# Moving the softmax division of a cross-attention loop from VectorE to GpSimd

## The chip, the cores and the metric

One Trainium2 chip, all 8 cores. Each core runs the same program on 4 of the 32 batch entries and exchanges nothing with the others. The metric is the device time of the slowest core, in microseconds (us). Each core has five engines with an instruction queue of their own: TensorE (PE; its weight loads are PEld), VectorE (DVE), ScalarE (ACT), GpSimd (POOL) and SyncE (SP, which here only issues DMAs). An engine works its queue off in order; engines wait for one another through semaphores.

## What is computed

Two layers, of 56 query tokens of width 256 against 1500 context tokens of width 128, for each batch entry. The second layer holds the code that is changed:

```
# layer 0: one wide head, gate, RMS norm
mem  = ctx @ W_mem.T
attn = softmax(x @ mem.T / 16)
c    = attn @ mem
x    = rmsnorm(x + sigmoid([x, c] @ W_gate.T + b) * c) * norm_w
# layer 1: 16 heads of 64, masked cross attention, then feed-forward
q    = layernorm(x) @ Wq / 8 ;  k, v = split(ctx @ Wkv)
sim  = where(mask, q @ k.T, -big)
p    = softmax(sim)                  # the division in here is what moves
x    = x + tanh(g1) * ((p @ v) @ Wo)
x    = x + tanh(g2) * (gelu(layernorm(x) @ W1) @ W2)
```

The mask is true only for the trailing, padded keys, at most 375 of the 1500. The kernel looks at the mask and takes a path that handles the last 375 keys alone when that is enough (it is for these inputs), and a general path otherwise.

## The kernel before

A core's 4 batch entries are two halves (h = 0, 1) of J = 2 entries. Layer 0 works on a half at a time: `scores0`, `probs0_T`, `contexts0`, `gate_rows`, `contexts0_T`, `projections0` on TensorE, and `fuse`, `hat`, `rms` on VectorE. `queries1` and `absorb` then make the queries of layer 1, already multiplied by the key weights, so that scores are taken against the context itself.

Layer 1's attention goes over 28 tiles (`TILES`), each of 128 rows (16 heads x 56 tokens of an entry is 896 rows, 7 tiles) by 375 keys. For tile n:

- TensorE `score_tile(n)`: three matmuls (L921 to L923, high and low parts of the operands) into one of two PSUM banks.
- VectorE `masked(n)` (L639): adds the mask, keeps the negated maximum, writes the tile into slot n % 8 of `sc`, which lies in `ctxT`.
- ScalarE `exp_tile(n)` (L409): exponential in place, with the row sums.
- VectorE `reciprocal(n)` (L645) of the sums, and `normalise(n)` (L650): the tile times the reciprocals, in place.
- TensorE `probs_T(n)` (L932): three transposes into PSUM.
- ScalarE `probs_hi(n)` (L416) and VectorE `probs_lo(n)` (L656): the transposed tile split into a high and a low part.
- TensorE `attend(u)` (L945 to L947): once a group of 3 or 2 tiles is there, the product with the context; ScalarE `outputs_in(u)` (L421) evicts it.

Each engine runs its own written-out loop, `fast()`, over n from -4 to 27. In step n TensorE does `score_tile(n + 4)`, then `probs_T(n + 1)`, then an `attend` if one is due, then work of the other layers that is tied to certain steps: in step -1 `contexts0(1, 2)`, in step 1 `gate_rows(1)` (L863), `contexts0_T(1)` (L867, L870) and `projections0(1)` (L875, L876), in step 3 `rows1(1)` (L880), in steps 4 and 5 `queries1(1, k)` (L894). VectorE does in step n `reciprocal(n + 2)`, `normalise(n + 2)`, `probs_lo(n)`, then extras (`contexts0_T_in(1)`, L586, in step 1; `fuse(1)`, from L592 on, in step 2; `hat(1)`, L610, in step 3; `queries_lo`, L632, in steps 8 and 12), then `masked(n + 4)`. ScalarE does `probs_hi(n)`, extras, `exp_tile(n + 3)`, `outputs_in`. In its step -1 the extra is `values_hi(1)` (L356), a rounding of the context of the second half, ahead of `exp_tile(2)`; in step 2 it is `gate(1)` (L374).

GpSimd has little to do: `context_lo(h)` (L281) and `values_lo(h)` (L287) subtract rounded copies from the context for each half, `stats(h)` (L295 to L303) and `stats2(h)` (L308, L310) make inverse square roots of variances of [128 x 1] columns. Its order in the kernel before is `context_lo(0)`, `values_lo(0)`, `stats(0)`, `context_lo(1)`, `values_lo(1)`, a branch on the flag that says whether the general path is needed, `stats(1)`, `stats2(0)`, `stats2(1)`. `values_lo(1)` waits for ScalarE's `values_hi(1)`.

All DMAs of this path are issued by SyncE; nothing in the change touches them.

Of the kernel before, what the change touches and what calls it, by code (L numbers as in the profile page):

```python
# [17 lines left out]
def xattn_kernel(nc, xt_wmem, gate_w, rows, ctxt_in, ctx_in, mask, wq_in_d, wkt_in_d, wv_in_d, wo_in_d, w1_in_d,  # L18
# [3 lines left out]
    ALU, ACT, AX = mybir.AluOpType, mybir.ActivationFunctionType, mybir.AxisListType  # L22
# [19 lines left out]
    TILES = NB * QT  # L42
# [4 lines left out]
    RING = 8  # L47
    LEAD = 4
# [5 lines left out]
    with ExitStack() as stack:  # L54
        def sb(name, shape, dt=fp32):
            return stack.enter_context(nc.sbuf_tensor(name, shape, dt))
# [6 lines left out]
        def sem(name):  # L63
            return stack.enter_context(nc.semaphore(name))
# [31 lines left out]
        sc = ctxT_flat[:, 0:RING * CH].rearrange("p (r m) -> p r m", r=RING)  # L96
# [50 lines left out]
        rsum = sb("rsum", [128, TILES])  # L147
# [37 lines left out]
            sem(n) for n in ("pe_hatT", "v_lnT", "a_lnT", "pe_q", "a_qT", "pe_a", "a_q", "v_q")]  # L185
        a_cT, p_cT, a_cn, p_cn, a_mask, a_gate = [
            sem(n) for n in ("a_cT", "p_cT", "a_cn", "p_cn", "a_mask", "a_gate")]
        pe_s, v_s, a_exp, v_rs, v_prob = [sem(n) for n in ("pe_s", "v_s", "a_exp", "v_rs", "v_prob")]
        pe_pT, a_pT, v_pT, pe_o, a_o = [sem(n) for n in ("pe_pT", "a_pT", "v_pT", "pe_o", "a_o")]
        pe_v, a_v, pe_att, v_x2, v_bns2, v_bn2 = [  # L190
            sem(n) for n in ("pe_v", "a_v", "pe_att", "v_x2", "v_bns2", "v_bn2")]
# [8 lines left out]
        def is_general(eng):  # L200

            eng.wait_ge(v_slow, 1)
            return eng.value_load(slow_row[0:1, 0:1], min_val=0, max_val=1)

        def last_keys(x):
            return x[:, :, LAST - ODD:M]
# [58 lines left out]
        @block.gpsimd  # L265
        def _(pool):
            g = nc.gpsimd
            g.memset(ident[:, :], 0.0).then_inc(p_step, 1)
            pool.wait_ge(p_step, 1)
            g.affine_select(out=ident[:, :], in_=ident[:, :], compare_op=ALU.not_equal, fill=1.0, base=0,  # L270
                            pattern=[[-1, 128]], channel_multiplier=1).then_inc(p_const, 1)
            g.memset(neg_half[:, :], -0.5)
            g.memset(ones[:, :], 1.0)
            g.memset(bias_neg[:, :], NEG).then_inc(p_const, 1)
            g.memset(vT[:, :, :, :, S:SP], 0.0).then_inc(p_pad, 1)

            def context_lo(h):

                b = slice(J * h, J * h + J)
                pool.wait_ge(a_cT, h + 1)  # L280
                g.tensor_tensor(cT_lo[:, b, :], last_keys(ctxT[:, b, :]), cT_hi[:, b, :].bitcast(fp32),  # L281
                                ALU.subtract).then_inc(p_cT, 1)

            def values_lo(h):
                b = slice(J * h, J * h + J)
                pool.wait_ge(a_cn, h + 1)
                g.tensor_tensor(cn_lo[0:KP, b, :, :], ctx[0:KP, b, NT - KT:NT, :],  # L287
                                cn_hi[0:KP, b, :, :].bitcast(fp32), ALU.subtract).then_inc(p_cn, 1)

            def stats(h):  # L290


                w, u, r2, v, rstd = [small[:, h, k:k + 1] for k in range(5)]
                pool.wait_ge(a_ssq, h + 1)
                g.tensor_scalar(w, ssq[:, h:h + 1], EPS1 / D, EPS1 * EPS0, ALU.mult, ALU.add).then_inc(p_w, 1)  # L295
                pool.wait_ge(p_w, 4 * h + 1)
                pool.wait_ge(v_bn, h + 1)
                g.tensor_tensor(u, w, mv[:, h, 1:2], ALU.add).then_inc(p_w, 1)
                pool.wait_ge(p_w, 4 * h + 2)
                g.tensor_tensor(r2, u, neg_half[:, :], ALU.pow).then_inc(p_r2, 1)  # L300
                g.tensor_scalar(v, ssq[:, h:h + 1], 1.0 / D, EPS0, ALU.mult, ALU.add).then_inc(p_w, 2)
                pool.wait_ge(p_w, 4 * h + 4)
                g.tensor_tensor(rstd, v, neg_half[:, :], ALU.pow).then_inc(p_rstd, 1)  # L303

            def stats2(h):
                u, r3 = [small[:, h, k:k + 1] for k in (5, 6)]
                pool.wait_ge(v_bn2, h + 1)
                g.tensor_scalar(u, mv[:, HALVES + h, 1:2], EPS1, None, ALU.add).then_inc(p_step, 1)  # L308
                pool.wait_ge(p_step, 2 + h)
                g.tensor_tensor(r3, u, neg_half[:, :], ALU.pow).then_inc(p_r3, 1)  # L310

            def general_inputs():

                for b in range(NB):
                    if b:
                        pool.wait_ge(a_o, QT * b)
                    pool.dma_start(ctxT[:, 0, :], ctxt_in[b]).then_inc(g_in, 16)
                    pool.wait_ge(g_in, 32 * b + 16)
                    pool.dma_start(mask_u8.rearrange("p b m -> p (b m)"),
                                   bass.AP(mask.tensor, mask.offset + b * M, [[0, 128], [1, M]])).then_inc(g_in, 16)  # L320
                    pool.wait_ge(g_in, 32 * b + 32)
                    g.tensor_scalar(mbias.rearrange("p b m -> p (b m)"), mask_u8.rearrange("p b m -> p (b m)"),
                                    1.0, -NEG, ALU.subtract, ALU.mult).then_inc(g_bias, 1)
                    if b == 0:
                        stats(1)
                    if b == J:
                        stats2(0)

            context_lo(0)
            values_lo(0)  # L330
            stats(0)
            context_lo(1)
            values_lo(1)
            general = is_general(nc.gpsimd)
            with pool.If(general == 0):
                stats(1)
                stats2(0)
                stats2(1)
            with pool.Else():
                pool.wait_ge(pe_s0, 3 * HALVES)  # L340
                pool.wait_ge(a_mask, 1)
                general_inputs()
                stats2(1)
# [197 lines left out]
        def _(dve):  # L541
            v = nc.vector
# [100 lines left out]
            def reciprocal(n):  # L643
                dve.wait_ge(a_exp, n + 1)
                v.reciprocal(rsum[:, n:n + 1], sums[:, n:n + 1]).then_inc(v_rs, 1)  # L645

            def normalise(n):
                p = sc[:, n % RING, :]
                dve.wait_ge(v_rs, n + 1)
                v.tensor_scalar(p, p, rsum[:, n:n + 1], None, ALU.mult).then_inc(v_prob, 1)  # L650

            def probs_lo(n):
                u = next(u for end, u in ENDS.items() if n <= end)
                cols = slice(128 * (n - FIRST[u]), 128 * (n - FIRST[u]) + 128)
                dve.wait_ge(a_pT, n + 1)
                v.tensor_tensor(pT_lo[0:KP, u % 2, :, cols], transposed(n), pT_hi[0:KP, u % 2, :, cols].bitcast(fp32),  # L656
                                ALU.subtract).then_inc(v_pT, 1)
# [46 lines left out]
            def fast():  # L704
                dve.wait_ge(a_mask, 1)
                for n in range(-LEAD, TILES):
                    if 0 <= n + LEAD - 2 < TILES:
                        reciprocal(n + LEAD - 2)
                        normalise(n + LEAD - 2)
                    if n >= 0:  # L710
                        probs_lo(n)
                    if n == 0:
                        contexts0_in(1)
                    elif n == 1:
                        contexts0_T_in(1)
                    elif n == 2:
                        fuse(1)
                    elif n == 3:
                        hat(1)
                        rms(1)  # L720
                        rows_in(1)
                    elif n == 8:
                        queries_lo(1, 0)
                    elif n == 12:
                        queries_lo(1, 1)
                    elif n == 23:
                        residual(0)
                    elif n == 24:
                        hat2(0)
                    elif n == 25:  # L730
                        rows2_in(0)
                    if n + LEAD < TILES:
                        masked(n + LEAD)
# [51 lines left out]
            with dve.If(general == 0):  # L785
                fast()
                last_stage()
# [6 lines left out]
        def _(pe):  # L794
# [128 lines left out]
                mm(bank, q_lo[:, b, cols], cT_hi[:, b, :], start=False, stop=True).then_inc(pe_s, 1)  # L923

            def probs_T(n):
                pe.wait_ge(v_prob, n + 1)
                if n >= TB:
                    pe.wait_ge(v_pT, n - TB + 1)
                else:
                    pe.wait_ge(v_q, 4)  # L930
                for t in range(KT):
                    ins = tr(ps[0:KP, TBANK + n % TB, t * 128:(t + 1) * 128],  # L932
                             sc[:, n % RING, t * KP:(t + 1) * KP], ident[:, :])
                ins.then_inc(pe_pT, 1)
# [256 lines left out]
```

## Time and profile before

| | |
|---|---|
| median of 3 runs | 129.31 us (127.86 to 130.67) |
| the profiled execution: its own time | 128.75 us |
| its span, first to last instruction, slowest core (core 2) | 126.8 us |
| spans of the 8 cores | 123.4 to 126.8 us |
| busy in the span: PE / DVE / ACT / POOL | 110.0 / 68.7 / 59.5 / 13.5 us |

The profile follows core 2 unless a core is named. 1.95 us of the profiled execution's own time lie outside the span. Start times are microseconds from the start of the span. The attention loop runs from about 42 us to 104 us; before it stand the loads and the first half of layer 0, behind it the feed-forward of both halves.

### The profile page before, as it was taken

To read this page: it belongs to the slowest core of one execution; us is meant where nothing else is said; L and a number is where in the kernel's file an instruction comes from. 1 tells how busy PE (TensorE), PEld (TensorE's weight loads), DVE (VectorE), ACT (ScalarE), POOL (GpSimd) and SP (SyncE) were. 2 spreads that over 40 slices of the span, in tenths; PEclk is the share of its full clock that TensorE was granted. 3 is DMA by queue.
4 is the path that set the end of the run, shared out by engine and by line. 5 is a ranking of instruction groups with operands and counts; after the bars stand their busy time and mean duration, and the time that the engine had idled before them with its cause. 6 is when DMAs were issued, how large, how long until landed. Compare 5 with 4: busy or idle time off the path is not lost.

```text
span 126.8 us, 2194 instructions; the slowest of 8 cores (123.4 to 126.8 us)
## 1 busy us (share of the span) xinstructions
PE 110.0 (87%) x792; PEld 91.4 (72%) x792; DVE 68.7 (54%) x206; ACT 59.5 (47%) x148; POOL 13.5 (11%) x28
## 2 busy tenths in 40 slices
PE   6747989629899999979998999999999999998940
PEld 6511378302699886969997999999997988978920
DVE  0602444061708799989579899967779500141010
ACT  0000790520396484546697787759377323502100
POOL 3000325022310060130000000000002000020000
PEclk9975699995999999999999999999999999999995
DMA  4999987999999500000071000000000000001010
GB/s 119 192 286 312 349 236 151 329 265 373 355 341 329 204 18 0 0 0 5 0 258 72 0 5 0 0 3 0 5 0 0 0 0 5 0 3 44 10 43 6
DMA packets 4752, 13.70 MB, mean 108 GB/s; under 512 B 892, under 2 KB 2688, under 8 KB 4352
## 3 DMA queue, kind: packets, MB, share of 16 engines
q1 hardware_dynamic: 4736, 13.50, 34.0%
q8 instruction: 8, 0.13, 0.5%
q14 instruction: 8, 0.07, 0.2%
HBM read 13.24 MB, written 0.26 MB: 106 GB/s over the span
## 4 chain that ended last, share of the span: by engine, by line
PE 49%; DVE 19%; DMA 16%; SPq 6%; issue 4%; ACT 3%; DVEq 0%; ACTq 0%
DMA ctxT<-in_ctxt 16%; PE ps L985 6%; PE ps L894 6%; PE ps L993 5%; SPq L221 5%; PE ps L969 4%; PE ps L932 4%; DVE ctxT L639 4%; PE ps L945 3%; DVE q_lo L632 3%; DVE ctxT L650 3%; PE ps L961 3%; PE ps L946 3%; PE ps L947 3%; PE ps L824 3%
## 5 line engine op out<-in xcount | busy, mean ns | idle before, releaser
L409 ACT ACTIVATE ctxT<-ctxT,cmin 128x375 f32<-128x375 f32 x28 | 17.0, 607 | 4.7 <-DVE cmin L639 4.3
L656 DVE TENSOR_TENSOR pT_lo<-ps,pT_hi 125x384 fp32r<-125x384 f32 x28 | 15.5, 553 | 5.1 <-ACT pT_hi L416 4.8
L824 PE MATMUL ps<-ctxT,q0T 128*64 128x500 f32 x24 | 10.1, 973 | 6.9 <-DMA ctxT<-in_ctxt 6.9
L639 DVE CUSTOM_DVE_ANT_0 ctxT<-ps,mbias 128x375 f32<-128x375 f32 x28 | 15.0, 539 | 1.3 <-PE ps L923 0.9
L416 ACT ACTIVATE pT_hi<-ps 125x384 fp32r<-125x384 f32 x28 | 13.6, 485 | 3.0 <-PE ps L932 3.0
L932 PE MATMUL ps<-ident,ctxT 128*125 128x128 f32 x84 | 13.7, 273 | 0.1
L650 DVE TENSOR_SCALAR ctxT<-ctxT,rsum 128x375 f32<-128x375 f32 x28 | 12.6, 450 | 1.0
L932 PEld LDWEIGHTS ps<-ident,ctxT 128*125 128x125 f32 x84 | 12.7, 186 | 0.4 <-DVE ctxT L650 0.3
L921 PE MATMUL ps<-cT_hi,q_hi 128*128 128x376 f32 x28 | 11.6, 413 | 0.6 <-DVE cmin L639 0.5
L945 PE MATMUL ps<-pT_hi,cn_hi 125*128 125x256 f32 (+1 forms) x36 | 11.8, 328 | 0.1
L824 PEld LDWEIGHTS ps<-ctxT,q0T 128*64 128x64 f32 x24 | 1.9, 194 | 12.9 <-DMA ctxT<-in_ctxt 8.1
L946 PE MATMUL ps<-pT_lo,cn_hi 125*128 125x256 f32 (+1 forms) x36 | 10.8, 300 | 0.0
L947 PE MATMUL ps<-pT_hi,cn_lo 125*128 125x256 f32 (+1 forms) x36 | 10.8, 299 | 0.0
L923 PE MATMUL ps<-cT_hi,q_lo 128*128 128x376 f32 x28 | 9.3, 334 | 0.0
L922 PE MATMUL ps<-cT_lo,q_hi 128*128 128x376 f32 x28 | 9.3, 334 | 0.0
L421 ACT ACTIVATE oT<-ps 128x256 f32<-128x256 f32 (+1 forms) x12 | 5.0, 418 | 8.4 <-PE ps L947 8.3
L985 PE MATMUL ps<-ffT,wq 128*128 128x112 f32 x64 | 7.8, 277 | 0.7 <-DVE ffT L620 0.7
L894 PE MATMUL ps<-lnT,wq 128*128 128x112 f32 x64 | 7.7, 276 | 0.6 <-ACT lnT L384 0.6
L985 PEld LDWEIGHTS ps<-ffT,wq 128*128 128x128 f32 x64 | 7.4, 192 | 1.1 <-issue 0.9
L894 PEld LDWEIGHTS ps<-lnT,wq 128*128 128x128 f32 x64 | 7.4, 192 | 0.8 <-issue 0.8
L969 PE MATMUL ps<-wo,vT 128*128 128x256 f32 x32 | 7.6, 380 | 0.0
L562 DVE TENSOR_REDUCE m<-ps 128x1 f32<-128x500 f32 x6 | 3.9, 674 | 6.6 <-PE ps L824 6.6
(104 smaller groups left out, 190.0 us busy)
## 6 DMA issues: line engine op xcount, KB each, us to landing
ctx<-in_ctx SPq DMA_DIRECT2D x4, 768.0 KB, 14.1
ctxT<-in_ctxt SPq DMA_DIRECT2D x6, 500.0 KB, 13.6
wq<-in_wq SPq DMA_DIRECT2D x2, 512.0 KB, 14.4
wo<-in_wo SPq DMA_DIRECT2D x1, 1024.0 KB, 18.7
ctxT<-in_w SPq DMA_DIRECT2D x1, 1024.0 KB, 10.5
wq<-in_w SPq DMA_DIRECT2D x1, 1024.0 KB, 5.9
pack<-in_rows SPq DMA_DIRECT2D x1, 901.0 KB, 14.5
wkT<-in_wkt SPq DMA_DIRECT2D x1, 512.0 KB, 14.0
```

The lines of the kernel that those rows point to most:

```text
L409: nc.scalar.activation(v, v, ACT.Exp, bias=cmin[:, n:n + 1], scale=-1.0, accum_out=sums[:, n:n + 1]).then_inc(a_exp, 1)
L416: nc.scalar.activation(pT_hi[0:KP, u % 2, :, cols], transposed(n), ACT.Copy).then_inc(a_pT, 1)
L639: v.tensor_tensor_reduce(out=sc[:, n % RING, :], in0=ps[:, SB[n % 2], ODD:ODD + CH], in1=mbias[:, b, :], scale=-1.0, scalar=-NEG, op0=ALU. ...
L650: v.tensor_scalar(p, p, rsum[:, n:n + 1], None, ALU.mult).then_inc(v_prob, 1)
L656: v.tensor_tensor(pT_lo[0:KP, u % 2, :, cols], transposed(n), pT_hi[0:KP, u % 2, :, cols].bitcast(fp32), ALU.subtract).then_inc(v_pT, 1)
L824: ins = mm(ps[SP * j:SP * j + SP, SET[h] + c, 0:BANK0], q0T[:, h * 128 + SP * j:h * 128 + SP * j + SP], ctxT[:, J * h + j, c * BANK0:(c + ...
L894: ins = mm(ps[:, QB[h][k], i * T:(i + 1) * T], wq[:, t, hp * 128:(hp + 1) * 128], lnT[:, t, :], start=(t == 0), stop=(t == DT - 1))
L932: ins = tr(ps[0:KP, TBANK + n % TB, t * 128:(t + 1) * 128], sc[:, n % RING, t * KP:(t + 1) * KP], ident[:, :])
L945: mm(ps[:, OB, 0:w], cn_hi[0:KP, b, t, :], hi, start=(t == 0), stop=False)
L946: mm(ps[:, OB, 0:w], cn_hi[0:KP, b, t, :], lo, start=False, stop=False)
L947: ins = mm(ps[:, OB, 0:w], cn_lo[0:KP, b, t, :], hi, start=False, stop=(t == KT - 1))
L985: ins = mm(ps[:, W1B[h][k], i * T:(i + 1) * T], w1[:, t, f * 128:(f + 1) * 128], ffT[:, t, :], start=(t == 0), stop=(t == DT - 1))
```

## The change

`normalise(n)` is issued by GpSimd. The reciprocal stays on VectorE. The transposes wait for GpSimd's semaphore in place of VectorE's. GpSimd's queue gets a loop over the steps behind its branch, in which `stats(1)` stands at step 2, behind the division of tile 4, and `stats2(0)` at step 23, behind that of tile 25.

```diff
@@ gpsimd
+            def normalise(n):
+                p = sc[:, n % RING, :]
+                pool.wait_ge(v_rs, n + 1)
+                g.tensor_scalar(p, p, rsum[:, n:n + 1], None, ALU.mult).then_inc(p_prob, 1)
...
             with pool.If(general == 0):
-                stats(1)
-                stats2(0)
+                for n in range(-LEAD, TILES):
+                    if 0 <= n + LEAD - 2 < TILES:
+                        normalise(n + LEAD - 2)
+                    if n == 2:
+                        stats(1)
+                    elif n == 23:
+                        stats2(0)
                 stats2(1)
@@ vector
-            def normalise(n):
-                p = sc[:, n % RING, :]
-                dve.wait_ge(v_rs, n + 1)
-                v.tensor_scalar(p, p, rsum[:, n:n + 1], None, ALU.mult).then_inc(v_prob, 1)
...
                         reciprocal(n + LEAD - 2)
-                        normalise(n + LEAD - 2)
@@ tensor
             def probs_T(n):
-                pe.wait_ge(v_prob, n + 1)
+                pe.wait_ge(p_prob, n + 1)
```

## Rows read from the trace of the kernel before

**Rows 1.** The page: busy time of each engine, share of the span, instructions.
```profile
PE 110.0 (87%) x792; PEld 91.4 (72%) x792; DVE 68.7 (54%) x206; ACT 59.5 (47%) x148; POOL 13.5 (11%) x28
```
**Rows 2.** Windows: us; busy PE, PEld, DVE, ACT, POOL (instructions); clock; DMA share, GB/s.
```profile
45.00:50.00 5.00, 4.81 (x39) 3.71 (x37) 4.89 (x17) 3.43 (x10) 1.94 (x1) 1.00 0.01 5
50.00:55.00 5.00, 4.37 (x25) 3.94 (x25) 4.79 (x16) 1.86 (x6) 1.50 (x5) 1.00 0.00 0
...
80.00:85.00 5.00, 5.00 (x44) 4.74 (x43) 4.00 (x14) 3.19 (x8) 0.00 (x0) 1.00 0.00 2
```
**Rows 3.** Chain that ended last, 46 to 55 us: start, us, what.
```profile
46.37 1.09 issue
...
53.85 0.42 DVE ctxT L650
...
55.11 0.44 PE ps L880 x2
```
**Rows 4.** VectorE's timeline: start, us, instruction, [idle before].
```profile
44.01 0.16 DVE L645 RECIPROCAL rsum<-sums 128x1 f32<-128x1 f32 x1 [0.30 <-ACT ctxT L409]
...
45.53 0.54 DVE L639 CUSTOM_DVE_ANT_0 ctxT<-ps,mbias 128x375 f32<-128x375 f32 x1
...
46.20 1.35 DVE L650 TENSOR_SCALAR ctxT<-ctxT,rsum 128x375 f32<-128x375 f32 x1
...
51.29 0.41 DVE L592 SCALAR_TENSOR_TENSOR ya<-ya,ps 128x256 f32<-128x256 f32 x1
...
53.85 0.42 DVE L650 TENSOR_SCALAR ctxT<-ctxT,rsum 128x375 f32<-128x375 f32 x1
54.19 0.55 DVE L656 TENSOR_TENSOR pT_lo<-ps,pT_hi 125x384 fp32r<-125x384 f32 x1
...
97.31 0.16 DVE L645 RECIPROCAL rsum<-sums 128x1 f32<-128x1 f32 x1
```
**Rows 5.** GpSimd's instruction groups: busy us, mean ns | idle before.
```profile
L281 POOL TENSOR_TENSOR cT_lo<-ctxT,cT_hi 128x752 fp32r<-128x752 f32 x2 | 3.5, 1772 | 17.1 <-ACT cT_hi L350 17.1
...
L301 POOL TENSOR_SCALAR small<-ssq 128x1 f32<-128x1 f32 x2 | 0.4, 190 | 0.2
...
L275 POOL MEMSET vT<- 128x256 f32 x1 | 0.3, 302 | 0.0
...
L268 POOL MEMSET ident<- 128x128 f32 x1 | 0.2, 204 | 0.3 <-POOLq L1182 0.3
```
**Rows 6.** GpSimd's timeline, `values_lo(1)` and the end of `stats(1)`.
```profile
45.39 1.94 POOL L287 TENSOR_TENSOR cn_lo<-ctx,cn_hi 125x768 fp32r<-125x768 f32 x1 [9.89 <-ACT cn_hi L356]
...
54.66 0.55 POOL L303 TENSOR_TENSOR small<-small,neg_half 128x1 f32<-128x1 f32 x1
```
**Rows 7.** ScalarE's timeline at `values_hi(1)` and `gate(1)`.
```profile
44.48 0.83 ACT L356 ACTIVATE cn_hi<-ctx 125x768 fp32r<-125x768 f32 x1
...
50.71 0.39 ACT L374 ACTIVATE ya<-ps 128x256 f32<-128x256 f32 x1 [0.87 <-PE ps L875]
```
**Rows 8.** TensorE's timeline in the loop.
```profile
44.78 0.49 PE L932 MATMUL ps<-ident,ctxT 128*125 128x128 f32 x3
...
49.98 0.70 PE L875 MATMUL ps<-wmz,c0T 128*128 128x256 f32 x2 [0.19 <-DVE c0T L586]
...
55.91 0.49 PE L932 MATMUL ps<-ident,ctxT 128*125 128x128 f32 x3
...
97.97 0.59 PE L932 MATMUL ps<-ident,ctxT 128*125 128x128 f32 x3
```
**Rows 9.** TensorE idle before scores0: core 0's and core 2's timelines.
```profile
7.86 1.09 PE L824 MATMUL ps<-ctxT,q0T 128*64 128x500 f32 x4 [2.06 <-DMA ctxT<-in_ctxt]
...
28.60 3.47 PE L824 MATMUL ps<-ctxT,q0T 128*64 128x500 f32 x8 [2.33 <-DMA ctxT<-in_ctxt]
```
**Rows 10.** Windows of core 2 around that idle time, columns as in Rows 2.
```profile
28.00:29.00 1.00, 0.40 (x2) 0.30 (x4) 0.31 (x1) 0.00 (x0) 0.81 (x3) 0.70 0.95 304
...
31.00:32.00 1.00, 1.00 (x4) 0.00 (x0) 0.00 (x0) 0.00 (x0) 0.00 (x0) 0.59 0.98 367
```

More of the change, by code:

```diff
@@ L187, in xattn_kernel @@
             sem(n) for n in ("a_cT", "p_cT", "a_cn", "p_cn", "a_mask", "a_gate")]
-        pe_s, v_s, a_exp, v_rs, v_prob = [sem(n) for n in ("pe_s", "v_s", "a_exp", "v_rs", "v_prob")]
+        pe_s, v_s, a_exp, v_rs, p_prob = [sem(n) for n in ("pe_s", "v_s", "a_exp", "v_rs", "p_prob")]
         pe_pT, a_pT, v_pT, pe_o, a_o = [sem(n) for n in ("pe_pT", "a_pT", "v_pT", "pe_o", "a_o")]
```

## The prediction, written before the changed kernel ran

> **What bounds the kernel now.** I read the page's first part, then the windows by stage, then the chain in order of time, then each engine's timeline around the division. TensorE is busy for 87% of the span, VectorE for 54%, GpSimd for 11% [rows 1], which makes GpSimd look free and VectorE look worth relieving. The windows say where that holds: from 45 to 55 us VectorE is busy 9.68 of 10 us and TensorE has gaps, while later, as at 80 to 85 us, TensorE is busy all 5 us and VectorE 4.00 [rows 2]. The chain agrees: up to 55.11 us it runs through VectorE, the division L650 among it, and then over to TensorE [rows 3]. So VectorE's work is worth something only in the first six or seven tiles, and behind them what counts is when TensorE can start a thing. What the page doesn't show is where GpSimd's 13.5 us lie: its longest instruction of the loop, `values_lo(1)`, runs from 45.39 to 47.33 us [rows 6], in that very stretch.
>
> **Part 1: what VectorE sheds.** 28 divisions, 0.42 us each; from one's start to the next instruction's start it is 0.34 us (53.85 to 54.19) [rows 4], so 28 x 0.34 = 9.5 us of VectorE's time. One of them took 1.35 us, beside GpSimd's L287, and the chain has 1.09 us of issue there [rows 3, 4, 6]. The trace thus shows that this form of instruction and a GpSimd instruction block one another. `masked` (L639), with one operand in PSUM, took its usual 0.54 us beside the same L287 [rows 4]. The Trainium skill (SBUF — State Buffer, Who interferes with whom) says that VectorE and GpSimd share a port pair as an exclusive lock, which a VectorE instruction wants in its two-port modes or with two SBUF inputs; the trace agrees with both halves, 1.35 against 0.42 us and 0.54 us unchanged. `masked`, `probs_lo` and `queries_lo` each have a PSUM operand, so I put contention of the moved divisions at nothing, and keep it for the third rival.
>
> **Part 2: what one division costs on GpSimd.** The trace has no such instruction there, so I bound it. GpSimd's [128 x 1] tensor_scalar takes 0.19 us. A memset grows from 0.204 us for 128 elements to 0.302 us for 256, 0.77 ns per element; a tensor_tensor, which reads two operands, took 1.772 us for 752 elements, so behind the same 0.19 us it takes 2.11 ns per element [rows 5]. 375 elements then take 0.19 + 0.29 = 0.48 us to 0.19 + 0.79 = 0.98 us. The division reads one tensor and writes one; with half the two-operand rate it takes 0.19 + 0.40 = 0.59 us, and I take 0.6 us. The Trainium skill (GPSIMD Engine Reference, Performance versus the Vector engine) gives elementwise work to VectorE as the rule and GpSimd half its speed; twice 0.42 us would be 0.84 us, and by that the sum below would be some 0.8 us larger. No run here shows that figure yet.
>
> **Part 3: the queue it is moved behind.** This is the term that decides. On GpSimd the division of tile 0 stands behind `values_lo(1)`, in order. `values_lo(1)` can't go earlier: it waits for ScalarE's `values_hi(1)`, which starts at 44.48 us and takes 0.83 us [rows 7], and nothing of the change moves that. Before, tile 0's reciprocal is there at 44.17 us [rows 4] and its transposes start at 44.78 us [rows 8]. After, `values_lo(1)` ends at about 47.25 us (it loses the little that VectorE's division held it up), the division of tile 0 at 47.85 us, and with 0.1 us for the semaphore the transposes start at 47.95 us: 3.2 us later. Queued behind these transposes on TensorE are `contexts0(1, 2)`, the scores of tiles 4 and 5, `gate_rows(1)` and `projections0(1)`, and VectorE waits for those: `fuse(1)`, `hat(1)`, hence the second half's queries. I put GpSimd's branch on the flag at nothing, since its queue can read the flag while `values_lo(1)` runs; without that cover it would add to the 3.2 us.
>
> **Part 4: what is given back.** VectorE is now early. L875 waited 0.19 us for VectorE's c0T [rows 8]; the tanh of `gate(1)` ended at 51.10 us and `fuse(1)` started at 51.29 us [rows 4, 7]. Both 0.2 us go: `fuse(1)` comes 3.2 - 0.4 = 2.8 us later. Between it and `hat(1)` stands one division less, 0.3 us: `rows1(1)` comes 2.5 us later than 55.11 us.
>
> **Part 5: the second queue.** The division of tile 5 now stands behind `stats(1)`, whose last instruction ended at 55.21 us [rows 6]. That comes with `fuse(1)`, at 58.0 us; plus 0.6 and 0.1 us, tile 5's transposes start at 58.7 us, against 55.91 us before [rows 8]: 2.8 us later, so the 0.3 us of part 4 are lost again. In step 23 the division of tile 26 stands behind `stats2(0)`. VectorE, one division lighter, feeds that 0.3 us sooner, so the transposes wait some 0.1 to 0.2 us.
>
> **Part 6: the steady loop.** From the end of a tile's reciprocal to the start of its transposes the kernel before leaves 0.50 us at the least (tile 27: 97.31 + 0.16 to 97.97 us) and less than 0.9 us in only four of 28 tiles (0, 11, 26, 27; tile 0 from 44.17 to 44.78 us) [rows 4, 8]. 0.6 us and 0.1 us fit into the rest, so the slower engine is hidden there; tile 11 loses 0.1 us. VectorE's relief gains 0.2 us or so where TensorE waited for it. These cancel: the sum is 2.8 us. At 0.48 us a division it is 2.4 us (0.12 each in parts 3 and 5, and nothing lost at tiles 11 and 26); at 0.98 us it is 4.3 us (0.38 in each of the two, and 0.4 us at tile 11 and 0.4 us at tiles 26 and 27).
>
> **Part 7: TensorE's clock.** While it waits for tile 0, TensorE stands still from about 44.95 to 47.95 us, 3 us, where before it had no gap. In this trace, over all eight cores, each of the 11 idle stretches of 1.79 us or more ahead of the early scores was followed by a fall of the granted clock to half (1.2 of 2.4 GHz), before the engine went on or shortly after; two of them are shown [rows 9]. Core 2 went on at 28.60 us; its clock is 0.70 in the microsecond from 28 on and 0.59 in that from 31 on, so half speed lasted from 28.4 to 31.8 us, 3.4 us [rows 9, 10]. No core shows a shorter one. If all of it lay behind the gap it would lose 1.7 us of work. A part lies in the gap: on core 2 the fall came 2.1 us after the engine went idle. So here 0.9 us of the 3.4 would pass in the gap, and 2.5 us behind it cost 1.25 us, as TensorE's work there is dense and everything else waits for it. I take 1.3 us, with 0 and 1.7 us as ends.
>
> **Sum.** 2.8 + 1.3 = 4.1 us. The profiled execution took 128.75 us, 1.95 us of it outside the span, which stays; 128.75 + 4.1 = 132.85 us. The median of the runs shown, 129.31 us, is 0.56 us above the profiled one, and I allow a little for that: 133.0 us.
>
> **Rivals.**
> - The clock holds. TensorE is dense up to the gap, unlike in the early stage, so the evidence isn't quite alike. Then 2.8 us remain: 131.6 us, on the line between no change and slower.
> - Not slower: tile 0 isn't held. If GpSimd took the division up while `values_lo(1)` still ran, or `values_lo(1)` were over before tile 0's reciprocal at 44.17 us, only the relief would be left. VectorE sheds six divisions ahead of `hat(1)` and the 0.93 us of blocking, but TensorE's run from 44.78 to L875 has no wait other than 0.19 us, so the gain is the 0.4 us of part 4 and the 0.3 us in front of `hat(1)`: 0.7 us, 128.1 us. It decides by the start of the first division on GpSimd, before 45 us or after 47 us. L287's start at 45.39 us, right behind its release at 45.31 us [rows 6, 7], speaks against it.
> - GpSimd is slow: nearer 1 us each, or slowed by VectorE (or VectorE by it) in spite of part 1. From about 0.9 us on the tight tiles 11, 26 and 27 wait. 128.75 + 4.3 + 1.3 = 134.4 us.
>
> **How the numbers follow.** Forecast 0.60, clock holds 0.23, slow GpSimd 0.11, not held 0.04, other 0.02. About 2% is what a measurement of this kernel can tell from no change; from 129.31 us that is 131.9 and 126.7 us. The forecast and the slow GpSimd lie above that, but for the forecast's lower edge; a division at 0.48 us and a cheap fall (2.4 + 0.9) still give 132.05 us. The clock case lies mostly below it. So slower 0.70, within 2% 0.27, faster 0.03. The low end of the range is the clock case with the cheap division, 128.75 + 2.4 = 131.15 us, less 0.5 us for the spread of the runs: 130.6. The high end is a division at 0.98 us with the full loss of clock, 128.75 + 4.3 + 1.7 = 134.75 us, with 0.4 us for the runs' median: 135.2.
>
> **What would show it.** The first division on GpSimd starts right behind L287, after 47 us, and lasts about 0.6 us; TensorE has an idle stretch of about 3 us ahead of the first L932, released by GpSimd; the granted clock is 0.50 somewhere between 46 and 52 us; VectorE has idle time there too; tile 5's transposes stand behind L303; behind 60 us TensorE is as dense as before, only later, and the stretch from `rows2(0)` to the end is as long as before. The prediction is wrong if `values_lo(1)` no longer stands between 45.4 and 47.3 us, if a division takes over 1 us, or if the clock stays full.

## The result, and the profile after

The changed kernel takes 136.85 us (median, 135.62 to 137.88) against 129.36 us: 1.061 times the kernel before, 95% interval [1.047, 1.074]. It is slower, as forecast, but by 7.5 us where 4 were forecast, and 136.85 us lies above the range's 135.2. Executions over 1.5% above the fastest of their kernel, or with one die slowed, are left out of every ratio given with an interval, so such a ratio isn't the quotient of the medians.

The whole time carries the loads with it: over the eight cores of the two profiled executions the first masked scores (`masked(0)`) start anywhere from 40.7 to 43.8 us. From there to the start of the last result on VectorE the program takes the same time on every core, within 0.1 us: 79.25 us before (median of the cores, 79.21 to 79.28) and 87.23 us after (87.19 to 87.29). I call this the stretch and use it below; it shows differences that the whole time can't.

The page of after: the line of [rows 1], and the chain by engine. VectorE sheds 10.9 us and GpSimd gains 34.3 us; GpSimd is now on the chain with 11%.

```profile
PE 114.6 (85%) x792; PEld 95.0 (70%) x792; DVE 57.8 (43%) x178; ACT 59.6 (44%) x148; POOL 47.8 (35%) x56
...
PE 46%; DMA 13%; issue 12%; POOL 11%; DVE 8%; ACT 3%; SPq 3%; POOLq 0%; DVEq 0%; ACTq 0%
```

Groups of after (busy us, mean ns | idle before, releaser), with the division first:

```profile
L315 POOL TENSOR_SCALAR ctxT<-ctxT,rsum 128x375 f32<-128x375 f32 x28 | 34.5, 1237 | 19.5 <-DVE rsum L655 19.4
L661 DVE TENSOR_TENSOR pT_lo<-ps,pT_hi 125x384 fp32r<-125x384 f32 x28 | 15.4, 551 | 18.4 <-ACT pT_hi L426 18.3
L936 PE MATMUL ps<-ident,ctxT 128*125 128x128 f32 x84 | 14.8, 286 | 6.2 <-POOL ctxT L315 6.0
...
L649 DVE CUSTOM_DVE_ANT_0 ctxT<-ps,mbias 128x375 f32<-128x375 f32 x28 | 15.0, 540 | 4.2 <-PE ps L927 3.8
```

One division takes 1.237 us, twice the 0.6 us put and beyond the upper bound of 0.98 us. TensorE now waits 6.0 us for it. VectorE's `masked` and `probs_lo` keep their length beside it (540 and 551 ns, 539 and 553 ns before).

GpSimd's timeline of after, answering to [rows 6]:

```profile
46.03 1.80 POOL L287 TENSOR_TENSOR cn_lo<-ctx,cn_hi 125x768 fp32r<-125x768 f32 x1 [11.93 <-ACT cn_hi L366]
47.81 3.69 POOL L315 TENSOR_SCALAR ctxT<-ctxT,rsum 128x375 f32<-128x375 f32 x3
...
60.30 0.57 POOL L303 TENSOR_TENSOR small<-small,neg_half 128x1 f32<-128x1 f32 x1
60.86 1.24 POOL L315 TENSOR_SCALAR ctxT<-ctxT,rsum 128x375 f32<-128x375 f32 x1
...
103.78 0.57 POOL L310 TENSOR_TENSOR small<-small,neg_half 128x1 f32<-128x1 f32 x1
104.34 2.46 POOL L315 TENSOR_SCALAR ctxT<-ctxT,rsum 128x375 f32<-128x375 f32 x2
```

Not every VectorE instruction is free of it. `rms(1)`, a tensor_scalar from SBUF to SBUF, before and then after, where the division of tile 5 runs beside it:

```profile
55.25 0.35 DVE L616 TENSOR_SCALAR x<-x,small 128x256 f32<-128x256 f32 x1 [0.20 <-POOL small L303]
```

```profile
60.90 0.68 DVE L626 TENSOR_SCALAR x<-x,small 128x256 f32<-128x256 f32 x1 [0.45 <-POOL small L303]
```

TensorE's timeline at the longer of its waits, answering to [rows 8]: tile 0, `rows1(1)`, tile 5, tile 11, tile 15, tiles 26 and 27.

```profile
49.12 0.59 PE L936 MATMUL ps<-ident,ctxT 128*125 128x128 f32 x3 [3.54 <-POOL ctxT L315]
...
60.51 0.44 PE L884 MATMUL ps<-ident,ya 128*128 128x128 f32 x2 [0.40 <-DVE ya L620]
...
62.16 0.59 PE L936 MATMUL ps<-ident,ctxT 128*125 128x128 f32 x3 [0.69 <-POOL ctxT L315]
...
75.76 0.59 PE L936 MATMUL ps<-ident,ctxT 128*125 128x128 f32 x3 [0.56 <-POOL ctxT L315]
...
83.52 0.59 PE L936 MATMUL ps<-ident,ctxT 128*125 128x128 f32 x3 [0.21 <-POOL ctxT L315]
...
105.64 0.59 PE L936 MATMUL ps<-ident,ctxT 128*125 128x128 f32 x3 [0.62 <-POOL ctxT L315]
...
106.85 0.59 PE L936 MATMUL ps<-ident,ctxT 128*125 128x128 f32 x3 [0.40 <-POOL ctxT L315]
```

The forecast's places are there: the division of tile 0 right behind `values_lo(1)`, that of tile 5 right behind `stats(1)`, those of tiles 26 and 27 right behind `stats2(0)`, and each time TensorE's transposes right behind the division. Four places come on top: tiles 15, 18, 21 and 25. For tile 15, its reciprocal and transposes before, then its division and transposes after:

```profile
75.35 0.16 DVE L645 RECIPROCAL rsum<-sums 128x1 f32<-128x1 f32 x1
...
76.48 0.49 PE L932 MATMUL ps<-ident,ctxT 128*125 128x128 f32 x3
```

```profile
82.23 1.23 POOL L315 TENSOR_SCALAR ctxT<-ctxT,rsum 128x375 f32<-128x375 f32 x1 [0.89 <-DVE rsum L655]
...
83.52 0.59 PE L936 MATMUL ps<-ident,ctxT 128*125 128x128 f32 x3 [0.21 <-POOL ctxT L315]
```

Before, these four tiles leave 0.98, 1.18, 1.10 and 1.26 us between the end of the reciprocal and the transposes: room for a division of 0.6 us, too little for one of 1.24 us. After, this way takes 1.38 to 1.39 us at these four, and their transposes start 0.05 us behind the end of the division, as those of tiles 0, 5, 11, 26 and 27 do.

And the clock, in windows of after's core 2 (columns as in [rows 2]):

```profile
49.00:50.00 1.00, 0.88 (x7) 0.76 (x9) 0.00 (x0) 0.25 (x1) 1.00 (x2) 0.80 0.00 0
50.00:51.00 1.00, 1.00 (x14) 1.00 (x12) 0.56 (x1) 0.82 (x3) 1.00 (x2) 0.50 0.00 0
...
53.00:54.00 1.00, 1.00 (x9) 1.00 (x8) 0.64 (x4) 0.64 (x2) 0.38 (x1) 0.99 0.00 0
```

It falls to half some 0.5 us after TensorE goes on (0.2 to 1.4 us on the eight cores) and comes back at 53.0 us, 3.4 us later; all eight cores show such a fall.

Marks of the stretch, medians over the eight cores, us behind `masked(0)` (worked out from the timelines of one profiled execution of each kernel; the last column is the stretch). Inside the stretch the granted clock stays full in all of these, but for the fall around the gap ahead of tile 0, which is there in the changed kernel, with 118 keys and with the tensor_tensor form. "queries" is the first matmul of the second half's queries, right behind tile 5's transposes; "values" the first of `values(0, 0)`, behind tile 16; "hidden" the first of `hidden(0, 0)`, behind tile 27.

| kernel | tile 0 | rows1(1) | queries | values | hidden | last result |
|---|---|---|---|---|---|---|
| before | 2.07 | 12.42 | 13.54 | 36.12 | 57.08 | 79.25 |
| after | 5.80 | 17.19 | 19.27 | 42.67 | 65.07 | 87.23 |
| after, 118 of 375 keys divided | 5.15 | 16.57 | 18.05 | 40.40 | 61.35 | 83.52 |
| after, 8 extra matmuls | 5.83 | 15.67 | 17.75 | 41.14 | 63.54 | 85.71 |
| after, values_lo(1) later | 2.90 | 12.74 | 14.82 | 38.21 | 60.61 | 82.78 |
| after, tensor_tensor form | 5.34 | 16.74 | 18.43 | 41.09 | 62.22 | 84.39 |
| after, both of these | 2.43 | 12.26 | 13.95 | 36.60 | 57.72 | 79.88 |
| after, tiles 0 to 5 on VectorE | 2.06 | 12.41 | 13.53 | 36.96 | 59.37 | 81.53 |
| before, no division | 2.05 | 11.79 | 12.93 | 35.20 | 56.16 | 78.32 |
| mixed | 2.07 | 11.82 | 12.97 | 35.32 | 56.29 | 78.45 |

Whole times that aren't given below: 132.85 us with 8 extra matmuls, 134.95 us in the tensor_tensor form, 129.74 us with tiles 0 to 5 on VectorE (one execution each; the kernel before took 128.91 us beside them), and 130.09 and 130.87 us with both repairs (before: 129.77 us).

### The profile page after: what moved, and what is told of

The parts are those of the page before. It is cut to its first block, busy times and chain, and to the rows that moved or that the text cites. A ratio compares the mean times of both kernels' runs of the same rounds, so it can differ in the third digit from the quotient of the medians.

```text
span 135.4 us, 2194 instructions; the slowest of 8 cores (130.8 to 135.4 us)
## 1 busy us (share of the span) xinstructions
PE 114.6 (85%) x792; PEld 95.0 (70%) x792; DVE 57.8 (43%) x178; ACT 59.6 (44%) x148; POOL 47.8 (35%) x56
## 4 chain that ended last, share of the span: by engine, by line
PE 46%; DMA 13%; issue 12%; POOL 11%; DVE 8%; ACT 3%; SPq 3%; POOLq 0%; DVEq 0%; ACTq 0%
DMA ctxT<-in_ctxt 13%; POOL ctxT L315 7%; PE ps L989 6%; PE ps L997 5%; PE ps L973 5%; PE ps L936 5%; PE ps L898 3%; PE ps L949 3%; SPq L221 2%; PE ps L805 2%; PE ps L951 2%; PE ps L950 2%; PE ps L965 2%; DVE q_lo L642 2%; PE ps L856 1%
## 5 line engine op out<-in xcount | busy, mean ns | idle before, releaser
L315 POOL TENSOR_SCALAR ctxT<-ctxT,rsum 128x375 f32<-128x375 f32 x28 | 34.5, 1237 | 19.5 <-DVE rsum L655 19.4
L936 PE MATMUL ps<-ident,ctxT 128*125 128x128 f32 x84 | 14.8, 286 | 6.2 <-POOL ctxT L315 6.0
L828 PE MATMUL ps<-ctxT,q0T 128*64 128x500 f32 x24 | 8.6, 819 | 6.1 <-DMA ctxT<-in_ctxt 6.1
L898 PE MATMUL ps<-lnT,wq 128*128 128x112 f32 x64 | 9.7, 320 | 0.6 <-ACT lnT L394 0.6
L898 PEld LDWEIGHTS ps<-lnT,wq 128*128 128x128 f32 x64 | 9.4, 236 | 1.0 <-issue 1.0
L287 POOL TENSOR_TENSOR cn_lo<-ctx,cn_hi 125x768 fp32r<-125x768 f32 x2 | 3.7, 1828 | 14.9 <-ACT cn_hi L366 14.9
L281 POOL TENSOR_TENSOR cT_lo<-ctxT,cT_hi 128x752 fp32r<-128x752 f32 x2 | 3.5, 1771 | 14.8 <-ACT cT_hi L360 14.8
```

The lines of the kernel that those rows point to most:

```text
L315: g.tensor_scalar(p, p, rsum[:, n:n + 1], None, ALU.mult).then_inc(p_prob, 1)
L898: ins = mm(ps[:, QB[h][k], i * T:(i + 1) * T], wq[:, t, hp * 128:(hp + 1) * 128], lnT[:, t, :], start=(t == 0), stop=(t == DT - 1))
L936: ins = tr(ps[0:KP, TBANK + n % TB, t * 128:(t + 1) * 128], sc[:, n % RING, t * KP:(t + 1) * KP], ident[:, :])
```

## The experiments

The theory after the result: the places of the forecast are right, and GpSimd's price is wrong. Rivals: the whole loop is slowed by GpSimd; VectorE's relief or the clock counts for more or less than was put. Where no core is named, rows are of the slowest core of the run.

**What one GpSimd instruction costs.**

```diff
+            a, c, half = ta[:, 0, :], ta[:, 1, :], CH // 2
...
+            step(g.tensor_scalar(a, a, tp[:, :], None, ALU.mult))
+            step(g.tensor_scalar(a[:, 0:half], a[:, 0:half], tp[:, :], None, ALU.mult))
+            step(g.tensor_scalar(c, a, tp[:, :], None, ALU.mult))
+            step(g.tensor_scalar(a, a, 1.0, None, ALU.mult))
+            step(g.tensor_scalar(a[:, 0:half], a[:, 0:half], 1.0, None, ALU.mult))
+            step(g.tensor_tensor(a, a, c, ALU.mult))
```

`ta` is a scratch tile of two times 375 columns, `tp` a column of ones; `step` lets GpSimd finish one instruction before the next. They stand at the start of the kernel before, where GpSimd is idle.

> The kernel before, with eight extra GpSimd instructions at its start, while GpSimd is idle there, on a scratch tile: the division's form over 375 and over 187 columns, the same into another tile, the same with an immediate in place of the column of scalars, and a tensor_tensor of 375. Output unchanged. If the price is set by the operand form, the immediate takes about 0.6 us and the column 1.24 us; if it is set by the element count alone, both take 1.24 us, and 187 columns 0.71 us (0.19 + 187 x 2.8 ns). By the forecast's rate (half of the two-operand 2.11 ns) 375 columns would take 0.6 us; the changed kernel's 1.24 us already speaks against it. tensor_tensor of 375: 0.98 us by the rows of before. The time of the kernel stays as before (within 1%), since GpSimd is idle there.

GpSimd's timeline of that kernel, in the order of the diff, behind the memset of the 750 scratch elements:

```profile
1.87 0.72 POOL L288 MEMSET ta<- 128x750 f32 x1
...
2.85 1.27 POOL L290 TENSOR_SCALAR ta<-ta,tp 128x375 f32<-128x375 f32 x1
4.22 0.78 POOL L291 TENSOR_SCALAR ta<-ta,tp 128x187 f32<-128x187 f32 x1
5.09 1.23 POOL L292 TENSOR_SCALAR ta<-ta,tp 128x375 f32<-128x375 f32 x1
6.41 1.16 POOL L293 TENSOR_SCALAR ta<-ta 128x375 f32<-128x375 f32 x1
7.65 0.69 POOL L294 TENSOR_SCALAR ta<-ta 128x187 f32<-128x187 f32 x1
8.43 0.98 POOL L295 TENSOR_TENSOR ta<-ta 128x375 f32<-128x375 f32 x1
```

The kernel's own time is 129.38 us, as before. The division costs its 1.2 us with VectorE out of the way (the first one ends at 4.12 us, and VectorE's first instruction behind a memset starts at 4.40 us), so contention isn't the reason. A column of scalars in place of an immediate makes 0.07 to 0.11 us of it. The rest is the form: a tensor_scalar, which reads one tensor, takes (1.27 - 0.78) / 188 = 2.6 ns per further element and 1.16 to 1.27 us for 375, against 0.98 us for a tensor_tensor that reads two. Why the form that reads one tensor is the slower one, no run shows. The expectation that an immediate would bring 0.6 us fell; 187 columns at 0.71 us were near (0.78).

**The price forecast, given back.** Here two thirds of each tile stay undivided, so that the instruction has the forecast's length.

```diff
             def normalise(n):
                 p = sc[:, n % RING, :]
                 pool.wait_ge(v_rs, n + 1)
+                p = p[:, 0:118]
                 g.tensor_scalar(p, p, rsum[:, n:n + 1], None, ALU.mult).then_inc(p_prob, 1)
```

> The changed kernel, but GpSimd divides only the first 118 of a tile's 375 keys (the others stay undivided), so that its instruction should take the 0.6 us that the forecast put: 0.29 us and 2.6 ns per element by the single-instruction run. Measured from the first masked scores (start of masked(0)) to the last result on VectorE, which is 79.25 us before and 87.23 us in the changed kernel. If the price of the instruction is the step that failed, the forecast's sum holds at this price: 2.8 us and 1.3 to 1.65 us of clock, 83.3 to 83.8 us, and tile 0's transposes come 3.1 to 3.2 us later than before. If something else was missed too, it stays at 85 us or more.

Measured: 131.80 us, ratio 1.032 [1.012, 1.052]; the group in its profile:

```profile
L316 POOL TENSOR_SCALAR ctxT<-ctxT,rsum 128x118 f32<-128x118 f32 x28 | 16.5, 591 | 30.4 <-DVE rsum L656 30.4
```

At 0.59 us tile 0 comes 5.15 - 2.07 = 3.1 us later and the stretch is 83.52 us, 4.3 us over before, inside the 83.3 to 83.8 us expected; the forecast's sum was 4.1. The cores don't agree here, which separates the clock. On six of them the stretch is 83.5 us. On core 7 the clock held through the gap (2.90 us), and the stretch is 81.96 us; on core 3 it was low for some 7 us in place of 3.4, and the stretch is 84.74 us. TensorE's row and the windows of core 7, then core 0, whose clock falls:

```profile
49.95 0.59 PE L937 MATMUL ps<-ident,ctxT 128*125 128x128 f32 x3 [2.90 <-POOL ctxT L316]
...
50.00:51.00 1.00, 1.00 (x13) 0.88 (x15) 0.00 (x0) 0.42 (x2) 1.00 (x2) 1.00 0.00 0
51.00:52.00 1.00, 1.00 (x15) 0.83 (x10) 0.86 (x2) 0.65 (x3) 0.03 (x1) 1.00 0.00 0
```

```profile
45.54 0.59 PE L937 MATMUL ps<-ident,ctxT 128*125 128x128 f32 x3 [2.96 <-POOL ctxT L316]
...
46.00:47.00 1.00, 1.00 (x12) 0.94 (x12) 0.31 (x1) 0.83 (x2) 0.62 (x2) 0.63 0.00 0
47.00:48.00 1.00, 1.00 (x11) 0.67 (x8) 0.25 (x1) 0.24 (x2) 0.00 (x0) 0.50 0.00 0
```

Core 7 gives the sum without the clock: 81.96 - 79.25 = 2.7 us, where the forecast had 2.8.

**The clock.** TensorE is kept at work through the gap by matmuls whose result nothing reads.

```diff
+                    if n == -1:
+                        for _ in range(12):
+                            mm(ps[:, OB, 0:D], ident[:, :], wmz[:, 0, :], start=True, stop=True)
                     if 0 <= n + 1 < TILES:
                         probs_T(n + 1)
```

> The changed kernel with 12 extra matmuls of 128 x 256 (some 3.1 us) into a PSUM bank that is free there, ahead of tile 0's transposes, so that TensorE works through its 3.5 us gap. If the fall of the clock behind the gap costs time, the clock stays full at 50 to 53 us and 1.2 to 1.7 us come back: ratio to before 1.047 to 1.052 in place of 1.06. If the clock's fall is hidden by waits for VectorE and GpSimd, the time stays within 0.4 us of the changed kernel's.

12 are too many: tile 0 starts 7.25 us behind `masked(0)`, 1.45 us later than in the changed kernel, and yet the stretch is 87.04 us, 0.2 us shorter. The whole time is 135.29 us, ratio 1.062 [1.049, 1.074], which can't tell the expected 1.047 to 1.052 from the changed kernel's 1.061; by the stretch the expected 1.2 to 1.7 us did not come back. With 8:

> The changed kernel with 8 in place of 12 extra matmuls ahead of tile 0's transposes (12 took about 1.4 us more than the gap has room for). The transposes start as in the changed kernel, 5.8 us behind masked(0); the clock stays full. If the fall of the clock costs what the row with 12 suggests (1.45 us later at the gap's end, 0.2 us earlier at the end of the kernel), masked(0) to the last result takes 1.6 us less than 87.23 us: 85.5 to 85.8 us. If the clock's fall is hidden, 87.2 us.

TensorE waits only 0.16 us ahead of tile 0, whose transposes start where they did in the changed kernel:

```profile
47.08 0.59 PE L936 MATMUL ps<-ident,ctxT 128*125 128x128 f32 x3 [0.16 <-POOL ctxT L315]
...
47.00:48.00 1.00, 0.93 (x11) 0.81 (x13) 0.00 (x0) 0.29 (x1) 1.00 (x2) 1.00 0.00 0
48.00:49.00 1.00, 1.00 (x16) 0.83 (x13) 0.73 (x2) 0.78 (x3) 1.00 (x2) 1.00 0.00 0
```

The stretch is 85.71 us: the fall costs 87.23 - 85.71 = 1.5 us, and core 7 above says 83.52 - 81.96 = 1.6 us.

**The queue at the head.**

```diff
             context_lo(1)
-            values_lo(1)
             general = is_general(nc.gpsimd)
...
                     if n == 2:
                         stats(1)
+                    elif n == 6:
+                        values_lo(1)
                     elif n == 23:
                         stats2(0)
...
```

> The changed kernel with values_lo(1) moved behind GpSimd's division of tile 8. Theory of the queue: tile 0's transposes come about 0.8 us later than before and not 3.7 us, TensorE's long gap and the fall of its clock are gone; left are tile 5 behind stats(1) (1 us in all), tile 11 (0.6 us) and tiles 26, 27 (1 to 1.6 us): 3 us over before, ratio 1.02 to 1.028, against 1.06 of the changed kernel. Rival, the 1.24 us of each division slow the whole loop: the head is worth its 3 us and no more, ratio 1.035 to 1.045.

Measured: 133.21 us, and a stretch of 82.78 us, 3.5 us over before (2.7% of 129 us). Tile 0 comes 0.83 us later, not 3.73. The order of GpSimd's queue at this one place, with the clock behind it, is worth 87.23 - 82.78 = 4.45 us of the 7.98. What is left is 1.3 us by the queries, 0.8 us more by "values" and 1.4 us more by "hidden". In the whole time (130.69 to 133.54 us, median 133.21 against 129.17 us, 1.031) this lies between the two expectations, so the marks have to decide: the loss comes in steps at the tiles named above, and between them, as from tile 6 to tile 10, the transposes stay 1.25 us later than before, which speaks against a loop that is slow throughout. It is 0.5 us more than I expected; the expectation had left out tiles 15, 18, 21 and 25.

**The tiles behind the head.**

```diff
+        ON_POOL = range(6, TILES)
...
-                    if 0 <= n + LEAD - 2 < TILES:
+                    if n + LEAD - 2 in ON_POOL:
                         normalise(n + LEAD - 2)
...
                         reciprocal(n + LEAD - 2)
+                        if n + LEAD - 2 not in ON_POOL:
+                            normalise(n + LEAD - 2)
...
```

> The changed kernel with the division of tiles 0 to 5 back on VectorE, tiles 6 to 27 on GpSimd. If the loss is made by the two queues at the head and the tight tiles behind, the head is as before (rows1(1) 12.4 us behind masked(0), the first queries 13.5 us), tile 11 costs 0.7 to 0.85 us and tiles 26 and 27 cost 1.4 us: 81.3 to 81.6 us from masked(0) to the last result. If the head's delay were only time that the TensorE-bound loop would have made up, or if the loop lost throughout, it is under 80 us or over 83 us.

The head is that of before to 0.01 us, and the stretch is 81.53 us as expected, but the loss isn't only where it was expected. By the starts of the transposes against before (medians of the cores), tile 11 costs 0.72 us, 0.36 us are given back at tile 14, tiles 15 and 16 cost 0.47 us, tiles 18 to 25 cost 0.8 us, and tiles 26 and 27 cost 0.9 us, of which 0.3 us are made good by the end. TensorE's longer waits for GpSimd in that kernel (tiles 11, 15, 26 and 27):

```profile
68.35 0.59 PE L945 MATMUL ps<-ident,ctxT 128*125 128x128 f32 x3 [0.57 <-POOL ctxT L316]
76.11 0.59 PE L945 MATMUL ps<-ident,ctxT 128*125 128x128 f32 x3 [0.22 <-POOL ctxT L316]
98.26 0.59 PE L945 MATMUL ps<-ident,ctxT 128*125 128x128 f32 x3 [0.62 <-POOL ctxT L316]
99.47 0.59 PE L945 MATMUL ps<-ident,ctxT 128*125 128x128 f32 x3 [0.40 <-POOL ctxT L316]
```

**Another form of the division.**

```diff
-                g.tensor_scalar(p, p, rsum[:, n:n + 1], None, ALU.mult).then_inc(p_prob, 1)
+                g.tensor_tensor(p, p, rsum[:, n:n + 1].to_broadcast([128, CH]), ALU.mult).then_inc(p_prob, 1)
```

> The changed kernel with the division written as a tensor_tensor with the reciprocals repeated along the row. If the form sets the price, it takes 0.98 us and not 1.24 us each, and the 0.26 us come back wherever GpSimd is waited for: tile 0, tile 5, tile 11, and twice at tiles 26 and 27, 1.0 to 1.3 us in all: 85.9 to 86.2 us from masked(0) to the last result, against 87.23 us. If GpSimd's rate in the loop is set by something else (VectorE's accesses beside it), it stays at 1.24 us and 87.2 us.

```profile
L315 POOL TENSOR_TENSOR ctxT<-ctxT,rsum 128x375 f32<-128x375 f32 x28 | 22.7, 816 | 27.7 <-DVE rsum L655 27.7
```

It is cheaper still, 0.82 us, and the stretch is 84.39 us: 2.8 us come back, more than the 1.0 to 1.3 expected at 0.26 us each. 0.84 of them are there by the queries (tiles 0 and 5), 2.0 us come behind them: at this price TensorE no longer waits at tiles 15, 18 and 21, and from the queries to the end only 0.25 us are lost in all. The median is that of six alike cores; on cores 1 and 4 the clock was low for 6.8 us in place of 3.4, and the stretch is 85.7 and 85.8 us. With both repairs:

> Both repairs of the changed kernel: values_lo(1) behind the division of tile 8, and the division as a tensor_tensor (0.82 us in place of 1.24). The reorder alone left 3.5 us over before (82.78 us from masked(0) to the last result). If that rest is the price at tile 5, tile 11 and tiles 26 and 27, five instructions and 0.42 us each at most, 2 us or more of it go: 80.2 to 80.8 us, 1 to 1.5 us over before's 79.25. If the rest were due to the order of GpSimd's queue alone, 82.5 us.

The stretch is 79.88 us, 0.6 us over before, somewhat better than expected.

**What VectorE's relief is worth.** The division is left out altogether; the probabilities stay undivided.

```diff
                         reciprocal(n + LEAD - 2)
-                        normalise(n + LEAD - 2)
...
-                pe.wait_ge(v_prob, n + 1)
+                pe.wait_ge(v_rs, n + 1)
```

> The kernel before with the division left out (the probabilities stay undivided; the transposes wait for the reciprocal). This bounds what VectorE's relief can bring if GpSimd cost nothing. Theory of the queue: TensorE sets the pace behind the first tiles, so the relief is worth 0.7 us, at most 1.5 us: ratio 0.988 to 0.995. Rival, VectorE bounds the first tiles and half its saving of 9.5 us comes through: 3 us or more, ratio under 0.977.

The stretch is 78.32 us, 0.93 us under before; the whole time 128.06 us, ratio 0.997 [0.968, 1.026], can't tell it. 9.5 us of VectorE's time are worth 0.9 us, even for nothing.

**A mixed kernel.** `ON_POOL` as above with the tiles that have room, the tensor_tensor form, `values_lo(1)` in step 8, and tile 5's division on VectorE behind `hat(1)`.

> A mixed kernel: tiles 1 to 4, 6 to 10, 12 to 14, 16, 17, 19, 20, 22 to 24 are divided on GpSimd (tensor_tensor form), the others on VectorE, tile 5 behind hat(1); values_lo(1) stands behind the division of tile 10. No division that TensorE waits for is on GpSimd, so the relief of VectorE should come through, up to the 0.93 us that leaving the division out gave: 78.4 to 78.9 us from masked(0) to the last result against 79.25 us, ratio 0.993 to 0.998, less than the runs can tell. Rival: VectorE's and GpSimd's divisions block one another and the time is as before or above it.

The stretch is 78.45 us on all cores (78.44 to 78.48), 0.8 us under before and 0.13 us over the kernel without a division. The whole time is 128.78 us, ratio 1.006 [0.997, 1.015]: the loads vary by more than the 0.8 us, so it isn't shown to beat the kernel before.

## Why the prediction was right in direction and wrong in size

- **What bounds the kernel.** Right. The relief was put at 0.7 us before costs; leaving the division out gives 0.93 us.
- **Part 1, contention.** Right for `masked` and `probs_lo`, whose lengths didn't move beside 34.5 us of GpSimd. By the lock that the Trainium skill describes (SBUF — State Buffer, Who interferes with whom), a VectorE instruction with at most one SBUF input stays free of GpSimd outside the two-port modes, and the trace agrees for these two (540 and 551 ns). The part left out `rms(1)` and `hat2(0)`, which have no PSUM operand: beside a division they took 0.68 us (0.35 before) and 0.60 us (0.41 before) on all eight cores. TensorE shows no wait behind either, so the sum isn't touched.
- **Part 2, the price: the step that failed.** 0.6 us was put, between 0.48 and 0.98 us; it is 1.237 us, and the prediction had named a division of over 1 us as a sign of its being wrong. The upper bound took a two-operand instruction to be the slower form per element. The single instructions show the reverse: for the same 375 elements the tensor_scalar took 1.23 to 1.27 us, the tensor_tensor 0.98 us. The Trainium skill (GPSIMD Engine Reference, Engine selection) puts one-input elementwise work on GpSimd at roughly line rate and only two-input work at half of VectorE's speed; here the measurement decides: 1.24 against 0.42 us, a factor of three.
- **Part 3, the queue at the head.** Right place and, at the forecast's price, right size: 3.1 us measured at 0.59 us, 3.2 put. At 1.24 us it is 3.73.
- **Parts 4 and 5.** At 0.59 us and full clock (core 7 of the run with 118 keys) `rows1(1)` comes 2.55 us later (2.5 put) and the queries 2.9 us (2.8 put).
- **Part 6.** Right at 0.6 us: behind the queries core 7 of the run with 118 keys loses nothing. The list of tight tiles holds for that price only. At 1.24 us tile 11 costs 0.7 us, tiles 15, 18, 21 and 25, with 0.98 to 1.26 us of room, cost some 0.9 us together (net of what tile 14 gives back), and the last two 0.9 us, of which 0.3 us are made good by the end. The "slow GpSimd" case put 0.4 us at tile 11, 0.4 us at the last two together and nothing at the other four, at 0.98 us. So the sign that TensorE would be as dense as before behind 60 us failed too; from "hidden" to the last result it takes 22.2 us in both kernels, as forecast.
- **Part 7, the clock.** 1.3 us put, 1.5 to 1.6 measured by two ways. It fell on all cores in the changed kernel, and on seven of eight at a gap of 2.9 to 3.0 us.
- **The sum.** 4.1 us put, 7.98 measured. Up to the queries the true price adds 5.73 - 1.52 - 2.91 = 1.3 us, twice 0.64 us (tiles 0 and 5). Behind them the changed kernel loses 7.98 - 5.73 = 2.25 us, where core 7 at 0.59 us gains 0.2 us: 2.45 us, at tile 11 and from tile 15 to tile 27. The clock adds 0.2 us. Together 3.95 us, against 7.98 - 4.1 = 3.9.

The rival of a slow GpSimd was what happened, beyond its own price, by the instruction itself and not by a slowing through VectorE; with 0.11 it had too little, and the range ended at 0.98 us because the bound did. That tile 0 isn't held, or that the clock holds, is refuted by the rows above.

## What to carry to other kernels

An idle engine is judged by its queue, not by its busy share: find what stands ahead of the moved instruction at the first place where somebody waits for it, and what that wait does to TensorE's clock. Before work is moved to another engine, time that very form of instruction there, alone; a bound from other forms is no bound. A slower engine is hidden only at the tiles whose room, from operand to use, is larger than that time, so list the room of every tile. And relief of an engine is worth only what the kernel gains when the work is left out, which one run tells.

## What the runs showed of the hardware that was not expected

- On GpSimd a tensor_scalar of 128 x 375 fp32 took 1.24 us, a tensor_tensor of two tiles 0.98 us, and a tensor_tensor whose second operand is one column repeated along the row 0.82 us.
- The clock after an idle gap isn't a matter of its length alone: in one execution a gap of 2.90 us on one core left it full, gaps of about the same length (2.91 us on core 5, 2.96 us on core 0) halved it for 3.4 us on six, and on one it stayed low for some 7 us.
- `rms(1)` on VectorE, a tensor_scalar of 128 x 256 from SBUF to SBUF, took 0.35 us with no division beside it, 0.68 us beside GpSimd's tensor_scalar of 1.24 us and 0.89 us beside the tensor_tensor of 0.82 us.
- Between the first masked scores and the last result this program takes the same time on all eight cores to 0.1 us; the spread of the whole time lies ahead of it (starts from 40.7 to 43.8 us) and behind it (2.6 to 4.9 us to the end of the span). Only with the clock differing between cores did the stretch differ.
